# Routing of a 64-expert mixture placed in the block-attention stage, routing of two 8-expert mixtures placed in the grouped attentions, and the state kernel placed beside the first experts

## What was changed

Two new classes hold routings cut into pieces (one piece for an engine and a group), which the attention's own loops call. For l0f2, `Routing` works in the stage of the block attention: group n's rows are normed, gated, chosen, ranked and sent at blocks 3 + 2n to 6 + 2n; the loop runs on after the last attention block, and the shared expert's 8 groups stand behind it. It borrows the attention's banks of PSUM. It finds the top 8 with `match_replace` and the slots with `max` over keys in place of the one-hot products of 2048 elements a partition. For l3f1 and l3f2, `RoutingApart` works in the grouped attention at blocks 4 + 2n to 8 + 2n, in the attention's bank `pb`; the loop goes 8 blocks further than before. The experts' first matrices are loaded in the attention's stage, and the stages' ends are no longer drained. The state kernel leaves the block attention: its steps are interleaved with the first experts' 64 units (l0f1). `route` stays as it was for l0f1.

```diff
@@ class FullAttention (grouped attention)
+    def blocks(self):
+        return range(-4, self.NB + (self.r.AFTER if self.r else 1))      # AFTER = 9
...
     def dve(...):
         for b, u in self.steps():
+            if self.r and u == 2:
+                self.r.dve_copy(v, b)
...
+            if self.r:
+                self.r.dve(v, b, u)
     def act(...):
+            if self.r and u == 2:
+                self.r.act_front(a, b)
...
+            if self.r and u == 2:
+                self.r.act_exp(a, b)
     def pe(...):
+            if self.r and u == 1 and b >= 4:
+                pe.wait_ge(self.xnT_ready, min(b + 4, self.NB))
+                pe.wait_ge(self.finished, min(b - 1, self.NB))
+                self.r.pe(pe, b)
+            if self.r and u == 2:
+                self.r.pe_read(pe, b)
@@ class RoutingApart
+    def pool(self, g, b):
+        if self.group(b, 4) is not None:
+            self.pool_row(g, self.group(b, 4))
+        if self.group(b, 8) is not None:
+            self.pool_send(g, self.group(b, 8))
+    def dve(self, v, b, u):
+        if u == 2 and self.group(b, 7) is not None:
+            self.dve_slots(v, self.group(b, 7))
+        if self.group(b, 5) is not None:
+            if u == 3:
+                self.dve_gates(v, self.group(b, 5))
+            if u == 4:
+                self.dve_choose(v, self.group(b, 5))
+            if u == 6:
+                self.dve_weights(v, self.group(b, 5))
+    def pe_front(self, pe, n):
+        pe.wait_ge(self.scaled, TPG * (n + 1))
+        for t in range(TPG):
+            ins = self.nc.tensor.transpose(self.bank[:, t * P:(t + 1) * P], self.source[:, TPG * n + t, :], self.c.ident[:, :])
+        ins.then_inc(self.fronted, 1)
+    def pe_read(self, pe, b):
+        if self.group(b, 4) is not None:
+            pe.wait_ge(self.xT_ready, self.group(b, 4) + 1)
+        if self.group(b, 5) is not None or self.group(b, 7) is not None:
+            pe.wait_ge(self.copied, (b - 5) // 2 + 1)
@@ class Routing
+    def dve_choose(self, v, n):
+        V, u = self.nc.vector, n % 2
+        for t in range(TPG):
+            ins = V.max(self.top[:, t, :], self.gates[:, t, :])
+        self.step(v, ins)
+        for t in range(TPG):
+            ins = V.match_replace(self.left[:, t, :], self.top[:, t, :], self.gates[:, t, :], -1.0)
+        self.step(v, ins)
+        V.tensor_scalar(self.mask[:, :, :], self.left[:, :, :], 0.0, None, ALU.is_lt).then_inc(self.masked, 1)
...
+    def pool_send(self, g, n):
+        g.wait_ge(self.rows_ready, TPG * (n + 1))
+        g.wait_ge(self.idx_ready, n + 1)
...
+        if n < self.SURE:
+            self.pool_scatter(g, n, self.early[n % 2])
...
+    def pe_shared(self, pe, k):
+        for f in range(self.F):
+            if f == self.F - 1 and k:
+                self.pe_out(pe, k - 1)
+            self.pe_hidden(pe, k, f)
@@ class BlockAttention
+    def steps(self):
+        return range(-5, self.NB + GROUPS + 2)
+    def shared(self, b):
+        k = b - self.NB - 1
+        return k if 0 <= k < GROUPS else None
...
     def dve(...):
+            to_row, to_gate, to_choose, to_slot = (self.group(b, n) for n in (3, 4, 5, 6))
             if self.real(b + 2):
                 self.dve_maxima(v, b + 2)
-            side(b)
+            if to_row is not None:
+                r.dve_rows(v, to_row)
+            if to_slot is not None:
+                r.dve_slots(v, to_slot)
+            if to_gate is not None:
+                r.dve_centre(v, to_gate)
...
+            if to_gate is not None:
+                r.dve_gates(v, to_gate)
+            if to_choose is not None:
+                r.dve_choose(v, to_choose)
+                r.dve_weights(v, to_choose)
...
+            if self.shared(b) is not None:
+                r.dve_shared(v, self.shared(b))
     def pe_weigh(...):
+        if self.group(n, 3) is not None:
+            pe.wait_ge(self.r.xT_ready, self.group(n, 3) + 1)
+        if self.group(n, 4) is not None:
+            pe.wait_ge(self.r.l_ready, self.group(n, 4) + 1)
+        if self.group(n, 6) is not None:
+            pe.wait_ge(self.r.rank_read, self.group(n, 6) + 1)
@@ def experts
         def _(v):
-            stream(v, units, V, step)
+            if not sk:
+                stream(v, units, V, step)
+                return
+            steps = sk.steps(v)
+            for n in range(units):
+                unrolled(units, V, n, step)
+                if not 9 <= n < 19:
+                    next(steps, None)
@@ def stages
-        lambda: block_attention(nc, c, "l0a", w),
-        lambda: moe64(nc, c, "l0f2", w),
+        lambda: attention_moe64(nc, c, "l0a", "l0f2", w),
```

More of the change, by code:

```diff
@@ L104, in stream, with unrolled, at @@
     steps(n // unroll - 1, True)
+def unrolled(n, unroll, k, step):
+    def at(d):
+        return ((k + d) // unroll, (k + d) % unroll, k + d) if k + d < n else None
+    step(at)
 def each(eng, n, unroll, body):
@@ L164, in pool, with dve_newton @@
             nc.gpsimd.tensor_tensor(y, y, t, ALU.mult).then_inc(self.newton if i < 2 else self.solved, 1)
-    def dve_newton(self, v):
+    def dve_newton(self, v, k=0):
         nc, w, y, t = self.nc, self.v[:, :], self.y[:, :], self.t[:, :]
-        v.wait_ge(self.seeded, 1)
+        v.wait_ge(self.seeded, k + 1)
         for i in range(3):
-            n = 4 * i
+            n = 8 * k + 3 * i
             if i:
@@ L175, in dve_newton @@
             v.wait_ge(self.newton, n + 1)
-            nc.vector.tensor_tensor(t, t, w, ALU.mult).then_inc(self.newton, 1)
+            nc.vector.scalar_tensor_tensor(out=t, in0=t, scalar=-0.5, in1=w, op0=ALU.mult, op1=ALU.mult).then_inc(self.newton, 1)
             v.wait_ge(self.newton, n + 2)
-            nc.vector.tensor_scalar(t, t, -0.5, 1.5, ALU.mult, ALU.add).then_inc(self.newton, 1)
-            v.wait_ge(self.newton, n + 3)
-            nc.vector.tensor_tensor(y, y, t, ALU.mult).then_inc(self.newton if i < 2 else self.solved, 1)
+            nc.vector.scalar_tensor_tensor(out=y, in0=t, scalar=1.5, in1=y, op0=ALU.add, op1=ALU.mult
+                                           ).then_inc(self.newton if i < 2 else self.solved, 1)
 class Carried:
@@ L854, in __init__ @@
                                 "oT_ready", "out_done", "finished"))
+    r = None
+    def blocks(self):
+        return range(-4, self.NB + (self.r.AFTER if self.r else 1))
     def steps(self):
-        for b in range(-4, self.NB + 1):
+        for b in self.blocks():
             for u in range(self.SUBS):
@@ L1548, in pool_residual, with group @@
                                      ).then_inc(self.xb_ready, 1)
+    def steps(self):
+        return range(-5, self.NB + GROUPS + 2)
+    def group(self, b, first):
+        g, odd = divmod(b - first, 2)
+        return g if not odd and 0 <= g < GROUPS else None
+    def shared(self, b):
+        k = b - self.NB - 1
+        return k if 0 <= k < GROUPS else None
     def pool(self, g, others):
@@ L1554, in pool @@
         g.wait_ge(*others)
-        for n in range(self.NB):
-            self.pool_residual(g, n)
+        for b in self.steps():
+            for n in (range(2) if b == -5 else (b + 6,)):
+                if self.real(n):
+                    self.pool_residual(g, n)
+            if self.group(b, 6) is not None:
+                self.r.pool_send(g, self.group(b, 6))
     def sp(self, sp):
@@ L1628, in dve_finish, with dve @@
                                      ).then_inc(self.finished, 1)
-    def dve(self, v, side, finished):
+    def dve(self, v):
+        r = self.r
         self.norms.dve(v, 0)
@@ L1633, in dve @@
         self.norms.dve(v, 1)
-        for b in range(-5, self.NB + 1):
+        r.dve_start(v)
+        for b in self.steps():
+            to_row, to_gate, to_choose, to_slot = (self.group(b, n) for n in (3, 4, 5, 6))
             if self.real(b + 2):
                 self.dve_maxima(v, b + 2)
-            side(b)
+            if to_row is not None:
[4 more added lines that the diff above has]
+                r.dve_centre(v, to_gate)
             if self.real(b - 1):
                 self.dve_divide(v, b - 1)
-            side(b)
             if self.real(b + 4):
                 self.dve_values(v, b + 4)
-            side(b)
             if self.real(b + 6):
                 self.dve_rows(v, b + 6)
-            if self.real(b - 2):
-                finished(b - 2)
+            if to_gate is not None:
[3 more added lines that the diff above has]
+                r.dve_weights(v, to_choose)
             if self.real(b - 1):
                 self.dve_finish(v, b - 1)
+                v.wait_ge(self.finished, b)
+                r.dve_stats(v, b - 1)
+            if self.group(b, 2) is not None:
+                r.dve_root(v, self.group(b, 2))
+            if self.shared(b) is not None:
+                r.dve_shared(v, self.shared(b))
+        r.dve_add(v, GROUPS - 1)
     def act_setup(self):
@@ L1704, in act_back, with act @@
```

(125 more changed lines are left out.)

379 lines of the change are left out of this document (added).

## The program it belongs to

```python
x = x + 0.5 * _L0_ffn_ref(_layernorm(x), ...)   # mixture of 64 (l0f1)
x = x + _L0_attn_ref(_layernorm(x), ...)        # block attention (l0a)
x = x + 0.5 * _L0_ffn_ref(_layernorm(x), ...)   # mixture of 64 (l0f2)
...                                             # low-rank ffn, state-space layer (l1a), ternary ffn, window attention
x = x + 0.5 * _L3_ffn_ref(_layernorm(x), ...)   # grouped attention, then mixture of 8 (l3f1)
x = x + _L3_attn_ref(_layernorm(x), ...)        # scan layer (l3a)
x = x + 0.5 * _L3_ffn_ref(_layernorm(x), ...)   # as l3f1 (l3f2)

def _L0_ffn_ref(x, ...):
    shared_out = _swiglu(x, shared_w1, shared_w2)
    gates = softmax(x @ wg.T); w_topk, idx_topk = top_k(gates, 8)
    ...
    rank = arange(A) - starts[se]; valid = rank < 160
    buf = zeros((64, 160, H)).at[se, rank].set(x[st], mode='drop')
    ...
    return shared_out + combined

def _L3_ffn_ref(x, ...):
    src = _rmsnorm(x + _gqa(x, ...), norm1_w)
    src = src + _moe(src, gate_w, w1, w2)       # sigmoid gates, top 2
    return _rmsnorm(src, norm2_w)
```

## Where the time went without the edit

| | |
|---|---|
| median of 3 runs | 3745.82 us (3744.85 to 3753.74) |
| span of the profiled execution | 3757.2 us |
| PE busy | 2708.3 us (72%) |
| DVE busy | 2187.6 us (58%) |
| POOL busy | 1881.8 us (50%) |
| ACT busy | 1428.8 us (38%) |

### Profiler output for the unedited kernel

How to read it: one execution, slowest core, us unless ns; L and a number is a source line. 1 busy time by engine, 2 the same in 40 slices (tenths; PEclk the granted TensorE clock), 3 DMA queues, 4 the chain that set the end, 5 groups by cost and what they waited for, 6 DMA issues and landing times. The chain is left out here.

```text
span 3757.2 us, 69951 instructions
## 1 busy us (share of the span) xinstructions
PE 2708.3 (72%) x24898; PEld 1764.5 (47%) x24898; DVE 2187.6 (58%) x5859; ACT 1428.8 (38%) x3006; POOL 1881.8 (50%) x2248
## 2 busy tenths in 40 slices
PE   3449947634698447899988999462788986999462
PEld 2238835422588133555555555352233333555352
DVE  6662347566433536478834775413699998676413
ACT  2112214211122314256542566133666661566233
POOL 4767750077277212257752111565688784111564
PEclk7779978677899778789987999586899997899586
DMA  8208951110398473000000000132212120010123
GB/s 335 69 6 212 227 129 36 46 68 18 90 222 204 162 204 121 9 17 16 17 2 15 18 18 12 53 83 72 90 46 90 48 88 12 18 21 12 53 82 90
DMA packets 222761, 294.24 MB, mean 78 GB/s; under 512 B 36342, under 2 KB 179575, under 8 KB 216320
## 3 DMA queue, kind: packets, MB, share of 16 engines
q1 hardware_dynamic: 168576, 245.68, 21.1%
q0 software_dynamic: 47616, 39.44, 5.4%
q10 hardware_dynamic: 6272, 5.24, 0.6%
HBM read 181.91 MB, written 107.12 MB: 77 GB/s over the span
## 5 line engine op out<-in xcount | busy, mean ns | idle before, releaser
L3637 PE MATMUL l3am_y<-l3am_hc,ident 128*128 128x512 f32 x512 | 286.8, 644 | 77.5 <-DVE l3am_hc L3526 77.2
L3297 POOL TENSOR_TENSOR l3am_db<-l3am_du,l3am_bs 128x512 f32<-128x512 f32 x256 | 318.5, 1273 | 47.6 <-DVE l3am_hh L3518 46.8
L3518 DVE TENSOR_TENSOR_SCAN l3am_hh<-l3am_dA,l3am_db 128x512 f32<-128x512 f32 x256 | 299.5, 1206 | 19.5 <-ACT l3am_dA L3427 10.1
L911 POOL TENSOR_TENSOR l2a_pT<-l2a_pT,kept 128x512 int32<-128x512 int32 x192 | 242.0, 1274 | 127.7 <-ACT l2a_pT L1114 127.3
L2628 POOL DMA_INDIRECT l0f_table<-l0f2e_y,l0f2e_idx x128 | 178.9, 1398 | 112.5 <-DVE l0f2e_idx L2600 66.0
L999 DVE CUSTOM_DVE_ANT_0 l2a_junk<-l2a_s,addend 128x256 f32<-128x256 f32 x512 | 187.3, 421 | 76.9 <-PE l2a_s L1228 63.4
L2211 POOL DMA_INDIRECT l0f_rows<-l0f1r_row,l0f1r_idx x160 | 173.9, 1087 | 83.8 <-issue 83.8
L2628 POOL DMA_INDIRECT l0f_table<-l0f1e_y,l0f1e_idx x128 | 178.9, 1398 | 67.2 <-issue 34.4
L992 DVE TENSOR_REDUCE l3f2a_mx<-l3f2a_s 128x2 f32<-128x512 f32 x256 | 165.6, 685 | 67.5 <-PE l3f2a_s L1228 66.2
L992 DVE TENSOR_REDUCE l3f1a_mx<-l3f1a_s 128x2 f32<-128x512 f32 x256 | 165.6, 685 | 67.0 <-PE l3f1a_s L1228 65.7
L3637 PEld LDWEIGHTS l3am_y<-l3am_hc,ident 128*128 128x128 f32 x512 | 96.3, 201 | 206.0 <-DVE l3am_hc L3526 142.3
(11 more groups left out here) (843 smaller groups left out, 7110.3 us busy)
## 6 DMA issues: line engine op xcount, KB each, us to landing
l3am_bs<-l3a_b SPq DMA_DIRECT2D x32, 1024.0 KB, 6.6
l0f1m_w<-in_L_ffn_expert_w SPq DMA_DIRECT2D x64, 384.0 KB
l0f2m_w<-in_L_ffn_expert_w SPq DMA_DIRECT2D x64, 384.0 KB, 3.2
l0f_rows<-blank SPq DMA_DIRECT2D x8, 1930.0 KB, 20.5
l0f1m_w<-in_L_ffn_expert_w SPq DMA_DIRECT2D x64, 192.0 KB
l0f2m_w<-in_L_ffn_expert_w SPq DMA_DIRECT2D x64, 192.0 KB, 3.5
l1a_top<-l1a_kernel SPq DMA_DIRECT2D x12, 1024.0 KB, 12.2
l3f_rows<-blank SPq DMA_DIRECT2D x8, 1440.0 KB, 11.1
```

Source lines behind the costliest of these rows:

```text
L911: self.nc.gpsimd.tensor_tensor(t, t, self.kept[:, f // 8 % 2, :].unsqueeze(1).to_broadcast([P, 2, 2 * P]), ALU.mult).then_inc(self.cut_g, 1)
L3297: G.tensor_tensor(db[j][n % 2][:, :], du[j][k % 2][:, :], bs[s // QUARTER][:, s % QUARTER, :], ALU.mult).then_inc(db_ready[j], 1)
L3518: V.tensor_tensor_scan(hh[j][n % 2][:, :], dA[j][n % 2][:, :], db[j][n % 2][:, :], 0.0, ALU.mult, ALU.add).then_inc(h_ready, 1)
L3637: T.matmul(yb[j][:, :], c.ident[:, :], hc[j][n % 2][:, :], start=(s == 0), stop=(s == N - 1)).then_inc(summed, 1)
```

## A guess before measuring

Each attention and its routing stood in series; GpSimd's scatters were to hide in the attentions, with TensorE limiting the grouped ones. Terms -146 - 56 + 10 = -192 us gave 3555 us, between 3490 and 3640.

## Measured

New time over old: 0.964, so faster.

The kernel after takes 3612.01 us (median of 4 runs, 3607.68 to 3616.55) against 3747.07 us for the kernel before (4 runs on the same chip): a ratio of 0.964, 95% interval 0.9626 to 0.9653, or 135 us less. The profiled execution has a span of 3605.9 us; it lies 151 us under the profiled span of before, partly because that execution of before (3757.2 us) lay about 10 us above its kernel's median: the window attention, which the change leaves alone, took 458 us in it (1556.49 to 2015.01) and 446 us in the one after (1486.74 to 1932.68).

The account below looks back on a forecast made before the run.

Parts of the forecast that it names:

- 64-expert routing: Block attention stage: the routing's 261 us become 25 us longer attention plus 90 us shared expert, 146 us less.
- the attention grows by only 25 us: Block attention: the state kernel leaves VectorE, a leaner routing of about 13 us a group enters; attention 25 us longer.
- The shared expert was put at 90 us: Behind block attention: 59 + 26 us of TensorE, about 90 us with waits; four groups' scatters end in its shadow.
- Grouped attentions: Both grouped attentions with 8-expert routings: TensorE is the limit; 93 us become 65, 28 us less each, 56 in all.
- 2.5 were assumed: Grouped attention: each block gains transposes, small products and waits for copies, about 2.5 us, 35 us in all.
- The tail: End of each grouped attention: the last group's gates, ranks and two sends, about 30 us.
- First experts: First experts: VectorE is busy 69 of 243 us, so the state kernel fits idle time; 10 us charged for jitter.
- The strongest way to the other side: Attentions: TensorE waits 8 us for VectorE in each block, experts 30 us longer; 3832 us, slower given chance 0.04.

## Afterwards

### Why the prediction was right in its range and wrong in two terms

The kernel became 135 us faster (3747.07 to 3612.01 us). **The main cause is that three routings left the line of stages and run beside attentions whose GpSimd had been nearly idle (busy 28 of 189 us and 62 of 350):** block attention and the 64-expert routing together fell from 440.8 to 348.9 us, and the two grouped attentions with their 8-expert routings gave 67 us by the totals, measured by putting just these back (3679.33 us), and 59 us by the stages of that run's trace. Against that stand 21 us that the first experts lost to the state kernel. The forecast, 3555 us between 3490 and 3640, had the direction and the main mechanism right, held the result in its range and was 57 us too low, since it charged nothing for one wait and too little for another.

No run tells the overlap from the leaner form of the routing: VectorE's work in the block attention and its routing fell from 303 to 178 us from the attention's first load to the experts' first rows, of which about 62 us are the state kernel (VectorE's gain in the first experts, 69 to 132). That the overlap is needed can be estimated: the attention took 180 us before, with the state kernel in it, and the scatters of the routing take 165 us (126 busy and 39 of issue), which in a row would be 345 us; with eight row buffers in place of four the whole stage, shared expert included, took 276.2.

**64-expert routing: -146 us forecast, -92 measured. This is the term that was mis-sized most.** The step that failed is that the attention grows by only 25 us, with the shared expert then standing over the scatters of four groups: it put the wait for a free row buffer at nothing. The scatters did start early, at 656 us, and ended about 823 us; but the attention's stretch had grown by about 100 us, from 180 (542 to 722) to 279 (565 to 845), and the shared expert began only at 845 us, behind the scatters. The routing has four row buffers, and GpSimd gives a buffer back only once its scatters have landed and, for the first three, once it has also issued the next group's. A group's 32 scatters take about 40 us (126 us busy and 39 of issue for four groups), while the attention delivers a group every two blocks, about 20 us. VectorE, which works in order, therefore stood three times ahead of a new group's rows, 78 us in all, with the attention's own work behind it; TensorE waited 83.6 us for those rows. With eight row buffers and nothing else changed the waits were 0.1 us and the kernel took 3539.63 us, 72 us less, although the scatters cost and ended the same; the shared expert then ran from 771 to 840 us beside them. It was not the amount of VectorE's work: that was 157 us with and without the stall.

The other pieces of this term held better. Without the stall the stretch from the attention's first load to the shared expert was 207 us (564 to 771), where the attention alone had needed 180 (542 to 722): 27 us longer, 25 forecast. The shared expert was put at 90 us with its waits and took 69 (from its first product at 844.67 us to the experts' first rows at 914.18; with eight row buffers 770.89 to 840.27). Its products were busy for 68 us in place of 85 us, at a granted clock of 1.00 of full speed (the higher of its two levels) in that stretch, where TensorE was busy 62 of 65 us; before, the mean clock over the whole routing stage was 0.70, with TensorE busy 108 of 261 us. With the stall taken away the stage gave 165 us (440.8 to 276.2), more than was forecast. So the stall's 73 us were in part offset, by luck, by a shared expert that had been put 20 us too long.

**Grouped attentions: -28 us each forecast, -33 and -36 in the traces** (-23 and -36 against the trace of the run in which just these were put back). The loads of a block's queries and keys, which give the pace, were 17.63 us apart before and, after, 18.67 and 19.64 in turn (last grouped attention):

```profile
3244.93 2.87 SPq L1194 DMA_DIRECT2D l3f2a_qk<-l3f2a_qkT  x4
...
3263.60 2.87 SPq L1194 DMA_DIRECT2D l3f2a_qk<-l3f2a_qkT  x4
...
3283.24 1.44 SPq L1194 DMA_DIRECT2D l3f2a_qk<-l3f2a_qkT  x2
```

That is 1.5 us a block where 2.5 were assumed, some 21 us over 14 blocks and not 35. The tail was put at 30 us for two sends; by difference it is about 36 (407 - 350 - 21). It has three sends: the last 24 scatters go out in one row from 3409.90 to 3440.5 us, since GpSimd sends group n at step 8 + 2n of the loop, which for groups 5 to 7 is step 18 to 22, while the attention's blocks are 0 to 15.

```profile
3409.90 1.03 POOL L875 DMA_INDIRECT l3f_rows<-l3f2a_row,l3f2a_idx  x1 [0.16 <-POOL l3f2a_row L865]
...
3439.55 0.98 POOL L875 DMA_INDIRECT l3f_rows<-l3f2a_row,l3f2a_idx  x1 [0.30 <-issue]
```

**First experts: +10 us forecast, +20.7 measured.** The argument was that VectorE was busy 69 of 243 us, so the state kernel would fit. It fits in amount (132 of 264 us), but not in place: each step of the state kernel, 1.21 us, stood between VectorE's scaling of one unit's output (y) and its product for the next unit (gT), on the loop that sets the unit's 3.88 us, and TensorE's waits for gT rose from 1.1 to 33.5 us. With the step issued into the wait ahead of y instead, these waits were 8.0 us and the stage took 255.4 us in place of 263.8. It did not come back to 243: GpSimd's scatters, 1398 ns each before, took 1522 ns on average in that run, and VectorE now waited 36.2 us for them. The Trainium skill (SBUF — State Buffer, "Who interferes with whom") states that a VectorE instruction with two inputs in SBUF contends with a GpSimd instruction that reads SBUF. The trace agrees in direction: most of the state kernel's steps have two such inputs, and the scatters took 1563 ns from 360 to 400 us, where every unit carried a step, against 1425 ns from 320 to 360 us, where most carried none; but from 400 to 440 us, where every unit carried one again, they took 1466 ns. That the contention is the cause, and that it is the whole of the remaining 12 us, was not shown.

**The strongest way to the other side** was a bad coupling of the in-order streams, with TensorE waiting 8 us for VectorE in every block and 3832 us in all. A coupling did come, but by one resource that can be counted, the row buffers, and at 78 us; the ordinary waits between engines stayed small (15.2 us of TensorE on the attention's maxima in block attention, 2.3 before).

### What to carry to other kernels

When work is moved beside another stage, do not only compare busy times: for every ring of buffers between an in-order producer and a slower consumer, compare the producer's pace (here a group in about 20 us) with the consumer's (about 40 us) and ask whether the ring holds the difference. If it does not, the producer stops, and all that stands behind it in its stream stops too; a buffer for every group was worth 72 us here. And filler work for an idle engine goes where that engine waits, not on the way from one unit's result to the next unit's input.

### What the runs showed of the hardware that was not expected

The time of GpSimd's indirect transfers changed with the work that VectorE did beside them, up in one place and down in another; no run isolates the cause. The row scatters took 987 ns beside the attention's and the routing's many small instructions, where they had taken 1088 ns beside the old routing's 2048-element ones; the accumulating scatters of the first experts took 1453 ns beside the state kernel's 1024-element products, and 1522 ns with the steps of the state kernel moved ahead of y, where they had taken 1398 ns without them. TensorE's granted clock was 1.00 in the shared expert from 849 us on (busy 62 of 65 us), 0.68 on average in the stretch before it with the 78 us of waits (busy 151 of 298 us), and 0.73 in that stretch with eight row buffers (busy 150 of 222 us).
